# Hyperbolic attention units in pairs: square root by table load, logarithm over two units, queries loaded in halves

## What was changed

Hyperbolic units go in pairs, over a period of 12 slots. ScalarE loads the table set of the square root, takes the root of both units, and loads the set of logarithm and exponential again. The last logarithm runs once per head over both units, the inverse once over both where no unit is on the diagonal. The buffers EH and A hold two units and two pairs instead of one unit and three units; the queries have three places instead of four and are loaded in halves of 1024 rows with a semaphore for each half. GpSimd's order is two additions, four squares, four subtractions.

```diff
-HYP_FIRST, HYP_LAST = 6, NSLOT - 2
-PERIOD = ("log", "root", "values", "dist", "logdist", "inverse")
-PACE = 2
-LOADING = {HYP_G: 40, MIX_G: 40, STD_G: 74}
+HYP_FIRST, HYP_LAST = 8, NSLOT - 1
+NPAIR = NK // 2
+PERIOD = 12
+STEPS_AT = {"root": 0, "dist0": 4, "dist1": 5, "log0": 6, "log1": 7, "inverse": 9, "values0": 13, "values1": 14}
+PACE = {"k": 2, "q": 1}
+THIRD = 2 * NP // 3
+LOAD_K = {COS_G: THIRD + 4, HYP_G: 2 * THIRD + 2, MIX_G: 4, STD_G: 18}
+LOAD_Q = {STD_G: (26, THIRD + 2), COS_G: (THIRD + 26, 2 * THIRD + 2), MIX_G: (2 * THIRD + 26, 2), HYP_G: (90, 12)}
...
-            s = where["log", n] - 4 + h // 2
+            s = where["root", n // 2] - 7 + n % 2 * 2 + h // 2
...
-        EH = sb("EH", [P, 1, G, QT])
-        A = sb("A", [P, 3, G, QT])
+        EH = sb("EH", [P, 2, G, QT])
+        A = sb("A", [P, 2, 2, G, QT])
...
-        QS = k["QS"] + [sb(f"QS{i}", [P, G, T], BF16) for i in range(2, NG)]
+        QS = k["QS"] + [sb("QS2", [P, G, T], BF16)]
...
-                def log_of_square(n):
-                    x = hyp_tile(EH, n)
-                    act.wait_ge(sq_done, 2 * n + 2)
-                    a.activation(x, x, ACT.Ln, bias=k["m_one"][:, :]).then_inc(ln1_done, 1)
-
-                def root(n):
-                    x = hyp_tile(EH, n)
-                    act.wait_ge(ln1_done, n + 1)
-                    a.activation(x, x, ACT.Exp, scale=0.5).then_inc(root_done, 1)
+                def root(m):
+                    a.preload_act_table_set("sqrt_and_others")
+                    for n in (2 * m, 2 * m + 1):
+                        x = hyp_tile(EH, n)
+                        act.wait_ge(sq_done, 2 * n + 2)
+                        a.activation(x, x, ACT.Sqrt, bias=k["m_one"][:, :]).then_inc(root_done, 1)
+                    a.preload_act_table_set("natural_log_exp_and_others")
...
-                def log_of_distance(n):
-                    act.wait_ge(ln2_done, n + 1)
-                    for h in range(G):
-                        x = A[:, n % 3, h, first_query(*UNITS[n % NU]):QT]
+                def log_of_distance(m, half):
+                    act.wait_ge(ln2_done, 2 * m + 2)
+                    for h in (2 * half, 2 * half + 1):
+                        x = A[:, m % 2, :, h, pair_query(m):QT]
                         ins = a.activation(x, x, ACT.Ln, bias=k["eps_dis"][:, :], scale=k["root"][:, h:h + 1])
                     ins.then_inc(ln3_done, 1)
...
+                def inverse(m):
+                    act.wait_ge(ln3_done, 2 * m + 2)
+                    if UNITS[2 * m % NU][1] >= JB * UNITS[2 * m % NU][0]:
+                        for n in (2 * m, 2 * m + 1):
+                            x = hyp_tile(A, n)
+                            ins = a.activation(x, x, ACT.Exp, scale=-1.0)
+                    else:
+                        x = A[:, m % 2, :, :, :]
+                        ins = a.activation(x, x, ACT.Exp, scale=-1.0)
+                    ins.then_inc(rec_done, 1)
...
-                for n in range(NK + 1):
-                    if n:
-                        add_root(n - 1)
-                    if n < NK:
-                        square(n, 0)
-                        square(n, 1)
-                    if n:
-                        subtract(n - 1, 0)
-                        subtract(n - 1, 1)
+                for m in range(NPAIR + 1):
+                    old, new = (2 * m - 2, 2 * m - 1), (2 * m, 2 * m + 1)
+                    if m:
+                        for n in old:
+                            add_root(n)
+                    if m < NPAIR:
+                        for n in new:
+                            square(n, 0)
+                            square(n, 1)
+                    if m:
+                        for n in old:
+                            subtract(n, 0)
+                            subtract(n, 1)
...
                         if what == "root":
-                            add_root(n)
+                            add_root(2 * m)
+                            add_root(2 * m + 1)
```

More of the change, by code:

```diff
@@ L78, in stack_rows @@
     return rows
-STACK_ROWS = stack_rows()
-STACK_DMAS = len(STACK_ROWS)
+K_ROWS, Q_ROWS = ([r for r in stack_rows() if r[0] == side] for side in "kq")
+K_DMAS, Q_DMAS = len(K_ROWS), len(Q_ROWS)
 def chain_steps(b, qt):
@@ L93, in hyp_passes, with stack_ready @@
 def hyp_passes():
-    order = [(what, n - 1 if what == "values" else n) for n in range(NK) for what in PERIOD]
-    order.append(("values", NK - 1))
+    order = sorted((PERIOD * m + off, what, m) for m in range(NPAIR) for what, off in STEPS_AT.items())
+    last = order[-1][0]
     at, where = {}, {}
[L98 to L104, removed]
-    return at, where
+    for place, what, m in order:
+        s = HYP_FIRST + place * (HYP_LAST - HYP_FIRST) // last
+        at.setdefault(s, []).append((what, m))
+        where[what, m] = s
+    return at, where
+def stack_ready(b, g, qt):
+    half = qt // 2
+    if b == 0:
+        return LOAD_Q[STD_G][half] + 14 if g == STD_G else 0
+    keys = (b if g in (MIX_G, STD_G) else b - 1) * BSLOT + LOAD_K[g] + 16
+    early = g == HYP_G or (g, half) == (MIX_G, 0)
+    queries = (b if not early or (g, half) == (HYP_G, 1) else b - 1) * BSLOT + LOAD_Q[g][half] + 14
+    return max(keys, queries)
 def side_plan(where):
@@ L209, in build_places @@
     return dict(k, KS=[sb(f"KS{i}") for i in range(2)], QS=[sb(f"QS{i}") for i in range(2)],
-                stack_loaded=[sem(f"stack_loaded{i}") for i in range(NG)],
+                k_loaded=[sem(f"k_loaded{i}") for i in range(NG)],
+                q_loaded=[[sem(f"q_loaded{i}_{half}") for half in range(2)] for i in range(3)],
                 v_stored=[sem(f"v_stored{i}") for i in range(2)],
@@ L261, with load_keys, load_queries @@
 PARTS = 64
[L264 to L268, removed]
+def load_keys(sp, k, d, b, g, at, i):
+    _, to, row, rows = K_ROWS[i]
+    part = d["parts_h"][b, 1, G * g:G * g + G, :, :]
+    src = part[:, row:row + rows, :].rearrange("h r t -> r h t")
+    sp.dma_start(k["KS"][at][to:to + rows, :, :], src).then_inc(k["k_loaded"][at], 16)
+def load_queries(sp, k, d, b, g, at, half, i):
+    _, to, row, rows = Q_ROWS[i]
+    t = slice(half * T // 2, (half + 1) * T // 2)
+    part = d["parts_h"][b, 0, G * g:G * g + G, :, t]
+    if rows == HD:
         src = part[:, row:row + rows, :].rearrange("h r t -> r h t")
@@ L352, in _ @@
                 load_x(2)
-                early = [(g, i) for g in (COS_G, HYP_G) for i in range(STACK_DMAS)]
+                early_k = [(g, i) for g in (COS_G, HYP_G) for i in range(K_DMAS)]
+                early_q = [(g, half, i) for g in (COS_G, HYP_G) for half in range(2) for i in range(Q_DMAS)]
+                first_at = {COS_G: 1, HYP_G: 0}
                 for m in range(NGRP + 2):
@@ L376, in _ @@
                     if m >= NT // U + 3:
[L377 to L381, removed]
+                        for g, i in early_k[:1]:
+                            load_keys(sp, k, d, 0, g, first_at[g], i)
+                        for g, half, i in early_q[:4]:
+                            load_queries(sp, k, d, 0, g, first_at[g], half, i)
+                        early_k, early_q = early_k[1:], early_q[4:]
+                for g, i in early_k:
+                    load_keys(sp, k, d, 0, g, first_at[g], i)
+                for g, half, i in early_q:
+                    load_queries(sp, k, d, 0, g, first_at[g], half, i)
                 for i in range(2):
@@ L835, in block_attend @@
         for g in range(NG):
-            stack_at[b, g] = place[g]
-            stack_nth[b, g] = sum(x == place[g] for x in stack_at.values())
+            k_at[b, g] = place[g]
+            k_nth[b, g] = sum(x == place[g] for x in k_at.values())
         place[HYP_G], place[MIX_G], place[STD_G] = place[MIX_G], place[STD_G], place[HYP_G]
@@ L912, in _, with load_k, load_q @@
             def _(sp):
-                def load_stack(b, g, some=range(STACK_DMAS)):
-                    for i in some:
-                        load_stack_rows(sp, places, d, b, g, stack_at[b, g], i)
+                def load_k(b, g):
+                    for i in range(K_DMAS):
+                        load_keys(sp, places, d, b, g, k_at[b, g], i)
+                def load_q(b, g, half):
+                    for i in range(Q_DMAS):
+                        load_queries(sp, places, d, b, g, q_at[b, g], half, i)
                 def load_v(b, g):
@@ L944, in _ @@
                     sp.sem_inc(y_stored[i], 16)
[L945 removed]
+                assert k_at[0, COS_G] == q_at[0, COS_G] == 1 and k_at[0, HYP_G] == q_at[0, HYP_G] == 0
                 for g in (COS_G, HYP_G, MIX_G):
@@ L1104, in _ @@
                         side_task(task)
-                    for what, n in passes.get(s - 2, []):
-                        if what == "values":
-                            values(n, True)
+                    for what, m in passes.get(s - 2, []):
+                        if what in ("values0", "values1"):
```

(23 more changed lines are left out.)

175 lines of the change are left out of this document (104 added, 71 removed).

## What the kernel has to compute

```python
def _hyp_attn(q, k, v, curv):
    eps = 1e-06
    tq = jnp.sqrt(1.0 / curv + jnp.sum(q * q, axis=-1, keepdims=True))
    tk = jnp.sqrt(1.0 / curv + jnp.sum(k * k, axis=-1, keepdims=True))
    inner = jnp.einsum('bhtd,bhsd->bhts', q, k) - tq * jnp.swapaxes(tk, -1, -2)
    arg = jnp.maximum(-curv * inner, 1.0 + 1e-07)
    dis = jnp.sqrt(1.0 / curv) * jnp.arccosh(arg)
    scores = 1.0 / (eps + dis) + _causal_bias(q.shape[-2], k.shape[-2], q.dtype)
    return jnp.einsum('bhts,bhsd->bhtd', jax.nn.softmax(scores, axis=-1), v)
...
x = x + _layernorm(_L0_attn_ref(_layernorm(x, axis=-1), ...), axis=-1)
x = x + _layernorm(_L0_ffn_ref(_layernorm(x, axis=-1), ...), axis=-1)
```

## Where the time went without the edit

| what | value |
| --- | --- |
| time, median of 3 runs | 3845.24 us (3843.19 to 3846.68) |
| the profiled execution, its own time | 3834.74 us |
| its span in the profile | 3832.9 us |
| TensorE busy | 2769.4 us, 72% |
| ScalarE busy | 2908.4 us, 76% |
| VectorE busy | 2408.0 us, 63% |
| GpSimd busy | 1929.6 us, 50% |
| mean granted TensorE clock | 0.838 |

### Profiler output for the unedited kernel

One profiled execution on the slowest core, in us unless ns is written; L12 is line 12 of the kernel. 1 busy time (PEld: TensorE's weight loads), 2 busy tenths in 40 slices (PEclk: granted clock), 3 DMA queues, 4 the chain that ended last, 5 costly groups with the idle time before them and its releaser, 6 DMA issues. The chain is left out here.

```text
span 3832.9 us, 46793 instructions
## 1 busy us (share of the span) xinstructions
PE 2769.4 (72%) x15484; PEld 1192.8 (31%) x15484; DVE 2408.0 (63%) x4599; ACT 2908.4 (76%) x3481; POOL 1929.6 (50%) x1242
## 2 busy tenths in 40 slices
PE   6777687887787878677787767778786745564746
PEld 3444322222222222122222221222221124453635
DVE  6777677777666767457677745767673225546464
ACT  4555598999988899998889899899989933323242
POOL 4555465656755576665555676566656611001010
PEclk9889798898888889789888978889897677676767
DMA  2355801102022110202211020220000030102000
GB/s 78 109 132 134 177 6 21 26 4 46 2 48 42 24 24 4 45 2 48 43 24 24 4 45 2 48 41 12 3 4 5 2 103 23 66 0 66 0 22 22
DMA packets 132035, 146.72 MB, mean 38 GB/s; under 512 B 47232, under 2 KB 116480, under 8 KB 131840
## 3 DMA queue, kind: packets, MB, share of 16 engines
q1 hardware_dynamic: 131840, 144.21, 17.6%
HBM read 91.76 MB, written 52.43 MB: 38 GB/s over the span
## 5 line engine op out<-in xcount | busy, mean ns | idle before, releaser
L1297 DVE TENSOR_REDUCE b_mxp<-b_side 128x1 f32<-128x512 f32 (+3 forms) x1600 | 902.4, 606 | 384.8 <-PE b_side L1056 195.9
L1213 POOL TENSOR_TENSOR b_A<-b_A,b_M 128x1024 f32<-128x1024 f32 (+3 forms) x320 | 646.6, 2033 | 636.9 <-ACT b_A L1168 604.9
L1139 ACT ACTIVATE b_E<-b_score 128x1024 f32<-128x1024 f32 x960 | 850.9, 887 | 117.3 <-PE b_score L1017 63.1
L1198 POOL TENSOR_TENSOR b_EH<-b_A 128x1024 f32<-128x1024 f32 (+3 forms) x320 | 519.0, 1637 | 258.1 <-DVE b_A L1309 258.0
L1037 PE MATMUL b_out<-b_E,b_V 128*17 128x512 f32 (+3 forms) x3840 | 532.9, 630 | 0.1
L1203 POOL TENSOR_TENSOR b_A<-b_A,b_EH 128x1024 f32<-128x1024 f32 (+3 forms) x160 | 408.1, 2550 | 109.7 <-ACT b_EH L1150 109.3
L1056 PE MATMUL b_side<-b_KS,b_QS 102*128 102x512 bf16 (+3 forms) x1040 | 364.5, 380 | 97.5 <-DVE b_mxp L1297 79.9
L1013 PE MATMUL b_score<-b_QS,b_KS 102*128 102x512 bf16 x960 | 310.6, 396 | 164.4 <-ACT b_E L1139 162.4
L1162 ACT ACTIVATE b_A<-b_A,k_eps_dis,k_root 128x512 f32<-128x512 f32 (+3 forms) x640 | 425.6, 739 | 0.0
L1263 DVE TENSOR_TENSOR b_A<-b_A,b_EH 128x1024 f32<-128x1024 f32 (+3 forms) x160 | 214.2, 1339 | 320.8 <-ACT b_EH L1150 320.1
L1309 DVE TENSOR_SCALAR b_A<-b_side 128x512 f32<-128x512 f32 (+3 forms) x640 | 360.3, 602 | 47.9 <-PE b_side L1067 41.3
(11 more groups left out here) (213 smaller groups left out, 4448.7 us busy)
## 6 DMA issues: line engine op xcount, KB each, us to landing
parts<-a_TS SPq DMA_DIRECT2D x32, 768.0 KB
k_QS<-parts SPq DMA_DIRECT2D x48, 256.0 KB
b_QS<-parts SPq DMA_DIRECT2D x48, 256.0 KB
v_dram<-a_V SPq DMA_DIRECT2D x16, 544.0 KB, 3.0
b_V<-v_dram SPq DMA_DIRECT2D x16, 544.0 KB, 4.4
a_X<-x SPq DMA_DIRECT2D x16, 512.0 KB, 7.3
y_dram<-b_YT SPq DMA_DIRECT2D x64, 128.0 KB, 2.0
c_Y<-y_dram SPq DMA_DIRECT2D x4, 2048.0 KB, 8.3
```

The costliest lines, as they stand in the source:

```text
L1139: a.activation(E[:, n % 2, 2 * half:2 * half + 2, c0:QT], score[half][:, :, c0:QT], ACT.Exp).then_inc(e_ready, 1)
L1198: g.tensor_tensor(hyp_tile(EH, n, half), x, x, ALU.mult).then_inc(sq_done, 1)
L1213: ins = g.tensor_tensor(x, x, M[:, hh, c0:QT], ALU.subtract)
L1297: v.tensor_reduce(mxp[:, j * G + h, c:c + 1], src[:, 0:wide], AX_X, ALU.min if g == HYP_G else ALU.max).then_inc(side_free, 1)
```

## Forecast, written ahead of the run

The prediction took ScalarE, busy 471 of 500 us, to set the attention's pace: 3845 us, less 120 of ScalarE work, plus 45 of new waits, gave 3770 us, with a range of 3700 to 3845.

## Measured

Change in run time: +1.4%.

The changed kernel takes 3898.82 us (median of 4 runs, 3895.54 to 3900.28) against 3845.24 us: a ratio of 1.0139, 95% interval 1.0121 to 1.0156. It is slower by 54 us, outside the forecast range.

A forecast was written before the change was run, and what follows sets the result against it.

The forecast's parts named there:

- The terms of ScalarE's work: Attention stage: ScalarE's work falls by about 120 us, from 2.2 us per full pair (48) and 0.5 per diagonal pair (32).
- the biased root: ScalarE, hyperbolic units: each square root costed like the biased logarithm, 2.00 us, two per full pair.
- a table load: ScalarE, each pair: two table loads of 1.283 us, 2.6 us against a gross gain of 3.8 us.
- the last logarithm: ScalarE, full pair: four instructions of 128x1024 at about 1.21 us replace eight of 128x512, a gain of 1.6 us.
- what comes off ScalarE comes off the end: Attention stage: ScalarE sets the pace, so time off it shortens the end if its queue stays fed; 120 less 45 us.
- new waits: Attention stage: uneven ScalarE work, with light slots then set by TensorE, gives back 45 us of the 120 us.
- the burst: ScalarE: both roots and both table loads fall into one slot of some 7 us; TensorE runs only about one slot ahead.
- The strongest way to a slower result: Attention: the 7 us slot costs 2 us of new waits per pair beyond the sum's saving, about 3885 us; slower 0.18.
- the small chance: Whole kernel: 0.18 for a slower result, against 0.75 for faster and 0.07 for within 0.2%.
- The halved queries: Query loads: split loads spread over a stage with DMA 16% busy, so nothing was expected from them.

## Afterwards

### Why the prediction was wrong

**The terms of ScalarE's work were nearly right.** The forecast was 120 us less work, with the biased root at 2.00 us, a table load at 1.283 us and the last logarithm at 1.21 us for 1024 columns. Measured were 1.996, 1.283 and 1.233 us, and ScalarE's busy time fell by 97 us (2908.4 to 2811.8). Which term the other 23 us belong to was not worked out.

**The step that failed is that what comes off ScalarE comes off the end.** The forecast read ScalarE's 471 us of 500 as the pace of the attention. But the slots pass through TensorE and VectorE too, in a fixed order, and TensorE can be only about one slot ahead. That relay was nearly as long. With the second pass of the root left out of the kernel before, ScalarE's busy time fell by 230 us and the time by 44, to 3800.5 us; with the table loads left out of the changed kernel, ScalarE's busy time fell by 214 us and the time by 38, to 3860.6 us. Of a gain of 97 us, at those rates, some 18 us would have arrived (an estimate from these two runs).

**The waits were mis-sized.** The forecast set 45 us for new waits. ScalarE's waits for scores grew from 103 to 275 us in the stretch from 500 to 2850 us, by 172 us. So the measured outcome is about 100 us less work and about 170 us more waits.

**The main cause: the paired order made the relay of TensorE and VectorE later, in two ways.** The next paragraphs take the two in turn. Three edits, one on top of the other, more than made up for the loss: 3899 us as changed, 3815 with the row maximum in one part, 3767 with the additions dealt out by unit as well, 3716 with the side work planned for the root pass.

Beside the scores, TensorE and VectorE share side work through two banks: reductions for the row maxima, the arguments of the hyperbolic units, and a split of the row maximum into three bfloat16 parts, a reduction and four dependent small steps of VectorE for which TensorE waits. All of it stands in fixed order with the scores that ScalarE waits for.

First, GpSimd runs the four subtractions of a pair and two additions of the next one back to back, and VectorE's additions and small steps are held up beside them. VectorE's busy time rose by 198 us with the same number of instructions, 92 of it in the additions of the root and some 90 in chains of small steps; TensorE's wait for the split of the row maximum rose from 43 to 118 us. With GpSimd's additions and subtractions cut to 16 columns of each head the changed kernel took 3768 us, 131 us less, with VectorE's addition of 128x1024 at 1.23 us instead of 2.05. Two edits that leave GpSimd its work come to the same: the row maximum in one part instead of three (83 us; in the unpaired kernel with halved queries the same edit gave 27), and additions by unit, VectorE the first unit of a pair and GpSimd the second (49 us). The Trainium skill gives a mechanism on its page "SBUF — State Buffer", section "Who interferes with whom": a VectorE instruction with two inputs in SBUF contends with a GpSimd instruction that reads SBUF, and a copy or cast in a two-port mode contends with GpSimd as well, for a shared pair of ports that whoever issues first holds for its whole instruction while the other is blocked. The durations agree: the second cast of 128x16 took 2.28 us beside GpSimd's instructions of 2.3 us, and 0.18 us on average with GpSimd cut; in which mode it ran the trace does not show. The same section says that reductions never contend on trn2, and the trace agrees: the reduction of the row maximum took 0.22 us in the midst of them.

What GpSimd adds to the loss of 54 us is not shown by this. The kernel before gained even more by the same cut, 162 us: ScalarE itself had waited 65 us for GpSimd there, and 22 us in the changed kernel. As far as the waits show it, the change moved the price of GpSimd from ScalarE's own waits into the relay.

Second, the two loads and the two roots take one slot of some 7 us, and the side work was planned as if all slots were alike. With GpSimd's additions and subtractions cut in both kernels, the paired one was still 84 us slower (3768 against 3684), although it has the halved queries as well. With one part and the additions by unit, moving side work into the slot after the root pass, with VectorE's addition behind it, took 51 us off (some 40 against the kernel before in the same group). On the changed kernel as it is such a plan gave only 19 us. Long additions alone do not explain that: they took 1.93 us for 128x1024 there, less than without the plan, while in the mended kernel VectorE's one addition for a pair took 4.32 us. TensorE's wait of 129 us for the split, which the plan left in place, may be the reason; no run shows it. Nor does the burst as such cost the time: with the root as logarithm and exponential in slots of their own, and the row maximum in one part, the kernel took 3822 us, against 3815 with the burst, while ScalarE was busy for 18 us more. So the two causes are not additive, and no one share can be given to each.

**The strongest way to a slower result was near the truth in time, and half of it in cause.** It named 2 us of new waits for each of the 80 pairs and 3885 us, against 3899. That figure is 3845 - 120 + 160; taken at its words, 2 us for a pair beyond what the sum saves, it would be 4005. The 160 us of waits are near the 172 measured. But they were put to the burst alone, and given the small chance. Pairs with logarithm and exponential in slots of their own, with no burst and the split in three parts, still took 3860.8 us.

**The halved queries were forecast to do nothing.** Alone on the kernel before they made it 37 us faster (3805.4 us). If the two parts of the change add up, the pairs without them would have been some 90 us slower than the kernel before. Why they help was not settled: ScalarE's idle time ahead of the plain exponentials is 92 us there against 117. The loads and the slots of the side work both moved, and no run parted the two.

**Where the gain of the pairs is:** the best unpaired version, with halved queries and one part, took 3778 us, and the mended paired one 3716 us. ScalarE's busy time is 2901 us in the one and 2801 us in the other, and now it does arrive in part.

### What to carry to other kernels

An engine that is busy 94% of a stage need not set its pace: take work off it in one run (leave a pass out) before costing a change by that work. When an order of work is made denser on GpSimd, look at the mean duration of VectorE's instructions, the small ones above all, since here the collisions showed as longer instructions and not as waits of VectorE. A longer instruction costs only what waits for it: the fastest version has long additions, but little waits for them. A long pass is best met by work of the other engines planned into its slot; here that gave 19 us with the chain of small steps in place, and 40 to 51 us without it and with the additions dealt out.

### What was not expected of the hardware

A chain of VectorE steps on 16 columns can take some 8 us beside a busy GpSimd: four steps were 1.30, 2.25, 2.28 and 2.28 us long, the last three the length of GpSimd's own instructions, where the last took 0.19 us with GpSimd's work cut. GpSimd's additions and subtractions cost both kernels more than was thought: 131 us of the changed one, and 162 us of the one before, where ScalarE waited for it directly as well. The 160 table loads took 1283 ns each, without exception, and hardly any idle time was noted before them (1.4 us in all for each of the two lines).
